# A graph network's edge counts: who evicts the counts and who makes the one-hot rows

### What does this kernel compute?

```python
h = jnp.maximum(_layernorm(x, axis=-1), 0.0)
h = jnp.concatenate([h, node_emb[node_type]], axis=-1)       # 1250 x 896
# three times, each followed by a relu:
xw = jnp.einsum('nd,rde->rne', h, w_rel)                     # 3 relations
msg = xw[edge_type, src]
count = jax.ops.segment_sum(onehot(edge_type), dst, num_segments=num_nodes)
inv = jnp.where(count > 0, 1.0 / jnp.maximum(count, 1.0), 0.0)
msg = msg * inv[dst, edge_type][:, None]
agg = jax.ops.segment_sum(msg, dst, num_segments=num_nodes)
h = agg + h @ w_root + bias
# at the end:
out = x + h
```

### What does the change do?

ScalarE copies each group's counts from PSUM to one of four tiles of two-byte numbers in SBUF (`win_tmp`), and VectorE adds that tile to `counts`. TensorE's bank is free when ScalarE has copied it. ScalarE makes the first source row of each group, VectorE the second and all key rows, GpSimd none. The chunks of the node axis are 416, 416 and 418 columns, so they start at even columns. The rounds in ScalarE's program come one earlier than its source rows did, and the weight split between the two early blocks follows a round of evictions.

```diff
-CHUNKS = ((0, 417), (417, 417), (834, 416))
+CHUNKS = ((0, 416), (416, 416), (832, 418))
...
-            with pool.Fori(0, GROUPS // RING) as it:
...
-                    pool.tensor_scalar(ring_src[0:SUB, slot, 0, :], iota_h[0:SUB, 0:P],
-                                       ring_keys[:, slot:slot + 1], None, ALU.is_equal).then_inc(src_hot, 1)
...
+            def source_square(g, slot):
+
+                nc.scalar.activation(src_squares[:, slot, :], iota_h[0:SUB, 0:P], ACT.Square, scale=-1.0,
+                                     bias=keys_t[:, 1, 0, bass.ds(g, 1)]).then_inc(src_squared, 1)
+
+            def source_row(g, slot):
+
+                act.wait_ge(src_squared, g + 1)
+                act.wait_ge(group_counted, g + RING_CREDIT - RING + 1)
+                nc.scalar.activation(ring_src[0:SUB, slot, 0, :], src_squares[:, slot, :], ACT.Relu, scale=-1.0,
+                                     bias=one[0:SUB]).then_inc(src_hot, 1)
+
+            def evict_round(it, between=None, ahead=True):
+
                 for slot in range(RING):
                     g = it * RING + slot
+                    if ahead:
+                        act.wait_ge(src_hot, g + 1)
+                        source_square(g + RING, slot)
                     if slot == RING - 1 and between is not None:
                         between()
+                    act.wait_ge(group_counted, g + RING_CREDIT + 1)
+                    act.wait_ge(group_added, g + TMP_CREDIT - TMP + 1)
+                    nc.scalar.activation(win_tmp[:, slot % TMP, :], trio[:, 1, slot % 2, 0:WIN_COLS],
+                                         ACT.Copy).then_inc(group_evicted, 1)
+                    if ahead:
+                        source_row(g + RING, slot)
...
                         take_root(0, b, early_accs[b], 0)
                         if b:
+                            for it in range(base, ROUNDS):
+                                evict_round(it, ahead=False)
                             high_h(0, b - 1, early_accs[b - 1])
                         for half in range(2):
+                            if b < EARLY - 1:
+                                evict_round(base + half)
                             split_w(0, b + 1, half, in_before(0, b) + scans(0) * SCAN_INC + (half + 1) * OWN_INC)
-                            if b < EARLY - 1:
-                                source_rows(ahead + half)
...
             def hot_rows(g, slot):
 
                 dve.wait_ge(group_counted, g + RING_CREDIT - RING + 1)
-                for u in range(SUBS - (slot in ACT_SLOTS)):
+                V.tensor_scalar(ring_src[0:SUB, slot, 1, :], iota_h[0:SUB, 0:P],
+                                keys_t[:, 1, 1, bass.ds(g, 1)], None, ALU.is_equal)
+                for u in range(SUBS):
...
-            def add_group(g, bank, first):
-                dve.wait_ge(group_counted, g + RING_CREDIT + 1)
-
-                dve.wait_ge(group_added, g + BANK_CREDIT)
-                add_window(bank, first).then_inc(group_added, 1)
+            def add_group(g, slot, first):
+                dve.wait_ge(group_evicted, g + BANK_CREDIT + 1)
+
+                dve.wait_ge(group_added, g + TMP_CREDIT)
+                add_window(win_tmp[:, slot % TMP, :], first).then_inc(group_added, 1)
...
                     pe.wait_ge(main_hot, g + 1)
-                    pe.wait_ge(src_hot, g + 1 + SRC_CREDIT)
-                    pe.wait_ge(src_hot_b, g + 1 + SRC_B_CREDIT)
-                    if slot in ACT_SLOTS:
-                        pe.wait_ge(act_hot, len(ACT_SLOTS) * it + ACT_SLOTS.index(slot) + 1)
-
-                    pe.wait_ge(group_added, g + BANK_CREDIT - 1)
+                    pe.wait_ge(src_hot, g + 1)
+                    pe.wait_ge(group_evicted, g + BANK_CREDIT - 1)
```

More of the change, by code:

```diff
@@ L47 @@
 BLOCKS = sum(T)
-CHUNKS = ((0, 417), (417, 417), (834, 416))
-CHUNK = 417
+CHUNKS = ((0, 416), (416, 416), (832, 418))
+CHUNK = 418
 BANK = 512
@@ L68 @@
 RING = 4
-ACT_SLOTS = (3,)
+TMP = 4
 FAR_STEPS = 7
@@ L121 @@
 DONE_CREDIT = 1
-SRC_CREDIT = 1
-SRC_B_CREDIT = 1
+TMP_CREDIT = TMP
 SCAN_INC = 2 * 16
@@ L282, in gnn_kernel @@
         src_squares = part[0:SUB, 0:RING * P // 2].bitcast(F16).rearrange("p (s c) -> p s c", s=RING)
+        win_tmp = h_b[:].rearrange("p a k n -> p (a k n)")[
+            :, 2 * N + NODE_TILES * RELS * P:2 * N + NODE_TILES * RELS * P + TMP * WIN_COLS].rearrange("p (s c) -> p s c", s=TMP)
         resid = flat_b[:, 0:2 * NODE_TILES * P].rearrange("p (s j c) -> p s j c", s=2, j=NODE_TILES)
@@ L294, in gnn_kernel @@
         rows_made, rows_kept = sem("rows_made"), sem("rows_kept")
[L295 to L298, removed]
+        main_hot, src_hot = sem("main_hot"), sem("src_hot")
+        src_squared = sem("src_squared")
+        group_counted, group_evicted, group_added = sem("group_counted"), sem("group_evicted"), sem("group_added")
         far_hot, far_counted, far_added = sem("far_hot"), sem("far_counted"), sem("far_added")
@@ L430, in _ @@
             join(2)
-            pool.wait_ge(keys_kept, 2)
-            with pool.Fori(0, GROUPS // RING) as it:
[L435 to L444, removed]
-                    pool.tensor_scalar(ring_src[0:SUB, slot, 0, :], iota_h[0:SUB, 0:P],
-                                       ring_keys[:, slot:slot + 1], None, ALU.is_equal).then_inc(src_hot, 1)
             for n in range(3, 7):
@@ L495, in split_w @@
                 ).then_inc(w_hi, 1)
-            def source_rows(it, between=None):
-                act.wait_ge(src_hot_b, it * RING + SRC_B_CREDIT)
+            def source_square(g, slot):
[6 more added lines that the diff above has]
+                                     bias=one[0:SUB]).then_inc(src_hot, 1)
@@ L508, in source_rows @@
                     if slot == RING - 1 and between is not None:
                         between()
-                    act.wait_ge(src_squared, g + 1)
-                    act.wait_ge(group_counted, g + RING_CREDIT - RING + 1)
-                    row = ring_main[0:SUB, slot, SUBS - 1, :]
-                    if slot in ACT_SLOTS:
-                        nc.scalar.activation(row, iota_h[0:SUB, :], ACT.Abs, scale=-1.0,
-                                             bias=keys_t[:, 0, SUBS - 1, bass.ds(g, 1)]).then_inc(col_far, 1)
@@ L524, in _ @@
+                    act.wait_ge(group_added, g + TMP_CREDIT - TMP + 1)
[3 more added lines that the diff above has]
+                        source_row(g + RING, slot)
             act.wait_ge(scales_ready, w_scaled_at(0))
             split_w(0, 0, 0, OWN_INC)
-            for n in range(ROUNDS_FIRST):
-                source_rows(n)
+            for slot in range(RING):
+                source_square(slot, slot)
@@ L528, in _ @@
+            for slot in range(RING):
+                source_row(slot, slot)
+            evict_round(0)
+            evict_round(1)
             split_w(0, 0, 1, IN0)
-            source_rows(ROUNDS_FIRST)
+            evict_round(2)
             def store(t):
@@ L598, in _ @@
                     for b in range(EARLY):
-                        ahead = ROUNDS_FIRST + b * EARLY_ROUNDS + 1
+                        base = ROUNDS_FIRST + b * EARLY_ROUNDS
                         high_embeddings(b)
@@ L603, in _ @@
                             for bank in range(2):
-                                source_rows(ahead + 2 * jj + bank, lambda: high_message(
+                                evict_round(base + 2 * jj + bank, lambda: high_message(
                                     0, b, 2 * jj + bank, bank, P, early_msgs[b]))
                         for j in range(NODE_TILES - 2, NODE_TILES):
-                            source_rows(ahead + j, lambda: high_message(
+                            evict_round(base + j, lambda: high_message(
                                 0, b, j, j % 2, P if j < NODE_TILES - 1 else LAST_ROWS, early_msgs[b]))
[L609 to L612, removed]
+                        base += NODE_TILES
+                        with act.Fori(base, base + K_TILES[0]) as it:
+                            evict_round(it)
+                        base += K_TILES[0]
                         take_root(0, b, early_accs[b], 0)
                         if b:
+                            for it in range(base, ROUNDS):
+                                evict_round(it, ahead=False)
                             high_h(0, b - 1, early_accs[b - 1])
                         for half in range(2):
+                            if b < EARLY - 1:
+                                evict_round(base + half)
                             split_w(0, b + 1, half, in_before(0, b) + scans(0) * SCAN_INC + (half + 1) * OWN_INC)
-                            if b < EARLY - 1:
-                                source_rows(ahead + half)
                     high_h(0, EARLY - 1, early_accs[EARLY - 1])
@@ L780, in hot_rows, with add_window @@
                 ins.then_inc(main_hot, 1)
-            def add_window(bank, first):
```

(18 more changed lines are left out.)

### What did one profiled run look like?

One profiled execution on the slowest core, in us unless ns is written; L12 is line 12 of the kernel. 1 busy time (PEld: TensorE's weight loads), 2 busy tenths in 40 slices (PEclk: granted clock), 3 DMA queues, 4 the chain that ended last, 5 costly groups with the idle time before them and its releaser, 6 DMA issues.

```text
span 1654.0 us, 28583 instructions
## 1 busy us (share of the span) xinstructions
PE 1537.3 (93%) x8768; PEld 862.3 (52%) x8768; DVE 754.6 (46%) x1326; ACT 415.4 (25%) x742; POOL 160.2 (10%) x420
## 2 busy tenths in 40 slices
PE   1369698999999999999999999999999999999997
PEld 1224253555555555555565656555555655556564
DVE  6879797862434333334434242433333242333323
ACT  5678787012021202111111202020211112011110
POOL 2077776000000000000000000000000000000000
PEclk9669799999999999999999999999999999999998
DMA  6611110011120202020211111020301011020100
GB/s 227 214 39 46 39 39 7 0 38 45 38 63 20 64 18 82 19 63 20 64 31 52 44 38 60 23 63 19 96 3 54 16 54 44 25 69 0 44 15 16
DMA packets 96250, 79.07 MB, mean 48 GB/s; under 512 B 4194, under 2 KB 84720, under 8 KB 96216
## 3 DMA queue, kind: packets, MB, share of 16 engines
q1 hardware_dynamic: 88536, 74.80, 14.5%
q10 hardware_dynamic: 7680, 3.84, 0.8%
HBM read 74.79 MB, written 3.84 MB: 48 GB/s over the span
## 4 chain that ended last, share of the span: by engine, by line
PE 82%; POOL 8%; issue 6%; DVE 2%; ACT 1%; POOLq 0%; DMA 0%; DVEq 0%; SPq 0%
PE trio L1195 37%; PE pair L1140 33%; PE trio L1159 11%; POOL inv L445 5%; POOL inv L444 1%; ACT counts L462 1%; POOL h_b L323 1%; POOL inv L438 1%; DVE inv L956 0%; PE trio L1237 0%; PE trio L1320 0%; POOL inv L436 0%; PE pair L1186 0%; PE trio L1070 0%; DVE counts L784 0%
## 5 line engine op out<-in xcount | busy, mean ns | idle before, releaser
L1195 PE MATMUL trio<-counts,msg 128*128 (+2 forms) x3240 | 579.4, 339 | 0.5 <-DVE inv L952 0.5
L1195 PEld LDWEIGHTS trio<-counts,msg 128*128 (+2 forms) x3240 | 314.5, 97 | 262.0 <-issue 1.8
L1140 PE MATMUL pair<-w_split,h_a 128*128 128x384 f16 (+1 forms) x2340 | 401.0, 327 | 0.0
L1140 PEld LDWEIGHTS pair<-w_split,h_a 128*128 (+2 forms) x2340 | 230.9, 100 | 149.5 <-issue 10.8
L862 DVE SCALAR_TENSOR_TENSOR msg<-pair,sc,msg 128x384 f16<-128x384 f32 (+2 forms) x180 | 111.0, 617 | 430.4 <-ACT msg L551 428.6
L551 ACT ACTIVATE msg<-pair,sc 128x384 f16<-128x384 f32 (+2 forms) x180 | 104.6, 581 | 622.1 <-PE pair L1140 622.1
L965 DVE SCALAR_TENSOR_TENSOR part<-trio,sc,inv 128x417 f32<-128x417 f32 x171 | 111.5, 652 | 303.2 <-PE trio L1195 299.1
L1140 PE MATMUL pair<-w_split,h_b 128*128 128x384 f16 (+1 forms) x1260 | 205.7, 326 | 0.0
L1140 PEld LDWEIGHTS pair<-w_split,h_b 128*128 (+2 forms) x1260 | 126.6, 100 | 78.5
L1159 PE MATMUL trio<-h_a,w_split 128*128 128x417 f16 (+2 forms) x702 | 132.7, 340 | 0.0
L848 DVE SCALAR_TENSOR_TENSOR w_split<-w_raw,sc,w_split 128x2048 f16<-128x2048 f32 (+2 forms) x38 | 76.1, 2002 | 96.2 <-ACT w_split L492 94.6
(11 more groups left out here) (142 smaller groups left out, 707.7 us busy)
## 6 DMA issues: line engine op xcount, KB each, us to landing
w_raw<-in_L_gnn_w_rel_dram SPq DMA_DIRECT2D x39, 384.0 KB, 3.3
w_raw<-in_L_gnn_w_rel_dram SPq DMA_DIRECT2D x57, 256.0 KB, 3.3
w_raw<-in_L_gnn_w_rel_dram SPq DMA_DIRECT2D x39, 192.0 KB, 2.7
msg<-in_L_gnn_w_rel_dram SPq DMA_DIRECT2D x12, 448.0 KB, 5.4
w_raw<-in_L_gnn_w_root_dram SPq DMA_DIRECT2D x13, 384.0 KB, 3.8
w_raw<-in_L_gnn_w_root_dram SPq DMA_DIRECT2D x19, 256.0 KB, 4.6
w_split<-in_L_gnn_w_rel_dram SPq DMA_DIRECT2D x9, 448.0 KB, 5.4
h_b<-in_x_dram SPq DMA_DIRECT2D x6, 576.0 KB
```

The lines of the kernel that those rows point to most:

```text
L1140: last = M.matmul(pair[0:rows, bank, 0:RELS * P], stationary, moving, start=(i == 0), stop=(i == len(passes) - 1))
L1195: last = M.matmul(trio[:, slot, c, 0:cw], msgs[pm][0:rows, bass.ds(j, 1), r * P:(r + 1) * P].rearrange("p j e -> p (j e)"), counts[0:rows, ...
```

### How long did it take before?

| | |
|---|---|
| median of 3 runs | 1656.19 us (1655.89 to 1656.49) |
| time of the profiled execution | 1655.89 us |
| its span in the trace | 1654.0 us |
| TensorE busy | 1537.3 us (93%) |
| VectorE busy | 754.6 us (46%) |
| ScalarE busy | 415.4 us (25%) |
| GpSimd busy | 160.2 us (10%) |
| chain of waits, by line | gathering matmuls L1195 37%, message matmuls L1140 33%, root matmuls L1159 11%, GpSimd source rows L445 5% |

### Faster or slower?

The kernel now needs 0.69% less time.

The changed kernel took 1644.92 us (median of 4 runs, 1643.99 to 1645.93), the kernel before 1656.04 us beside it. The ratio is 0.9931, with a 95% interval of 0.9917 to 0.9945: 0.7% faster, some 11 us.

The account below looks back on a forecast made before the run. ScalarE's work per group, through the loop over two PSUM banks, was to bound the counting rounds. Terms of +15, +13, +4 and +2 us made +34 us: 1689 us predicted, range 1672 to 1706.

Parts of the forecast that it names:

- ScalarE's price of a group: In the counting, Square 0.32, Relu 0.35 and eviction 0.55 us: 1.22 us a group, 4.9 us a round, on the path.
- The root rounds, +15 us: The 14 counting rounds with the root product, 3.82 us each before, were each to take 1.1 us more.
- the message rounds, +13 us: The 20 counting rounds with messages, 4.8 us each before, were each to take 0.65 us more.
- The split of the weights behind a round of evictions, +4 us: Between the two early blocks, the weight split was to come behind a whole round of evictions, costing 4 us.
- the last round behind the root's eviction, +2 us: At the counting's end, the last round was to wait for the root's eviction of 1.85 us, costing 2 us.
- The first three rounds stay.: The first three rounds of the counting were to take as long as before, adding nothing.
- The new chunk borders leave the matmul columns the same.: The chunks of 416, 416 and 418 columns were to leave the matmul columns unchanged; no time was given for them.
- The strongest other way: In the counting, ScalarE overlaps to about 0.9 us a group, TensorE alone sets message rounds: 1648 us; faster in all 0.07.

### Why was the prediction wrong?

It forecast 34 us more (1656 + 34 is 1690 us; it wrote 1689); the kernel became some 11 us faster. The main cause of the measured outcome is the new chunk borders, which the prediction set at nothing: put alone into the kernel before, they brought 1648.91 us (0.37%), and the part behind the counting fell from 1372.6 to 1365.6 us. The new counting with the old borders took 1651.78 us (0.27%).

Where the forecast was off is another matter. Between +34 us and the -9.8 us of the two traces lie 44 us: 32 of them lie in the rounds, whose terms were ScalarE's price of a group, 7 in the part that the borders made shorter and 5 at the start. Step by step:

**ScalarE's price of a group.** The prediction gave a Square 0.32, a Relu 0.35 and an eviction 0.55 us, 1.22 us in all. This is the term that was mis-sized: the trace after shows steps of 0.29, 0.29 and 0.35 us, 0.93 us in all. The small instructions were priced by busy time over count, which came out above their steps. The eviction was sized by the duration of a message eviction that stood alone, 0.58 us for 384 columns, and that eviction also scales by a value per partition. The kernel before held a better row, three evictions to two bytes one behind the other, each a Relu without a scale (ScalarE's timeline):

```profile
49.12 1.31 ACT L482 ACTIVATE h_a<-trio 128x512 f16<-128x512 f32 x3
```

These are 1250 columns in 1.31 us, about 1.05 ns a column with everything, which would have priced 360 columns at 0.38 us, an estimate. The Trainium skill, in "ScalarE: Activation LUTs", section "What ACT_TABLE_LOAD costs", gives 0.186 us and 0.833 ns for each element to an instruction whose scale and bias are immediates, and an overlap of some 0.093 us between neighbours: estimates of 0.49 us for an eviction of 360 columns and 0.39 us from one start to the next. The trace has 0.46 us from start to end and 0.35 us from start to start, so it comes near, and the measurement decides.

**The root rounds, +15 us, and the message rounds, +13 us.** Both terms were that price times the rounds. At 0.93 us a group a round is 3.74 us, just under the 3.82 us that GpSimd set before, and the first seven root rounds up to the root's eviction took 27.3 us in both traces: +0. In the message rounds ScalarE no longer set the pace; TensorE was busy for 48.62 of 49.37 us in the first ten, and the two stretches of ten became 1.3 and 2.4 us shorter. That ScalarE's work per group would set the time at the forecast price was right: with every eviction made twice, so that a group cost 1.29 us, the kernel took 1689.8 us. That this is so near the forecast time is in part luck, as that kernel also has the gains of the borders and of the earlier start.

**VectorE.** The prediction expected it to get somewhat faster and to stay below ScalarE. It did: its add fell from 0.525 to 0.396 us and its 360-column row from 0.295 to 0.267 us, and in the first root rounds it was busy for 23.25 of 25.00 us where ScalarE was for 24.65. Whether the add gains by reading two-byte numbers from SBUF or by GpSimd's silence was not tried apart.

**The split of the weights behind a round of evictions, +4 us, and the last round behind the root's eviction, +2 us.** Both came: 19.1 us instead of 15.0 from the root's eviction to the second embeddings, and 1.8 us in the last stretch, where TensorE waited 1.92 us for a group's eviction.

**"The first three rounds stay."** They did not: the first count began 4.0 us earlier, and the three rounds ended 5.2 us earlier. Before, GpSimd stood between its copy at 79.72 us and its first gate, a tiny multiply, at 86.92 us, with nothing that the profile shows, and the first count waited for GpSimd's source row. With this late start put back into the kernel after, the first count came at 87.28 us and the counting ended 2.3 us later, at 280.66 us; the kernel took 1649.81 us. This head start pays most of the counting's gain. The wait stood in the chain of the kernel before as "issue" ahead of GpSimd's rows, and the prediction gave it no term. TensorE's granted clock is not behind it, although it differed between the two traces (0.64 from 41 to 83 us and 0.50 from there to the first embeddings before, 1.00 in both after): in the trace of the kernel with every eviction made twice it was 0.63 and 0.50 there, and the first count came at 83.50 us.

**"The new chunk borders leave the matmul columns the same."** True, and yet 180 gathering matmuls went from 32.13 to 31.82 us. The columns were not the whole cost; where the moving operand, the row of `counts`, starts was part of it. From start to start, a matmul whose chunk begins at column 0 took 176.2 ns in every kernel, with 416, 417 or 418 columns; the second chunk took 179.3 ns from column 417, and with the same 416 columns 178.7 ns from 418 and 175.8 from 416. In the gathering, the rows of `counts` are 1264 columns apart, so that with borders at 416 and 832 every operand starts at a multiple of 16 columns (32 bytes) within the table. With even borders at 418 and 834, 180 matmuls took 32.09 us and the part behind the counting 1371.3 us, nearly as before. In the root products the rows of the operand are 1250 columns apart, so most starts are no such multiples under either borders, and these gained only 0.03 us per 54 matmuls. The runs show that the start does it, that the chunk's width does not, and that an even start is not enough; why such a start costs more is not shown.

**The strongest other way.** The prediction named small ScalarE instructions overlapping to about 0.9 us a group, for 1648 us. This came: 0.93 us a group. The time that goes with it, the counting alone with the old borders, was 1651.78 us; that the whole change came out below 1648 us is the borders' doing, which this way did not have.

### What carries over to other kernels?

Price an instruction that will stand in a full queue by the steps between starts of its own kind in a row, the same source, output type and scale, and not by the duration of one that stands alone. When a diff also moves borders or offsets of what TensorE streams, look at what multiples the starts are, in every matmul that uses them: a small change that runs through the whole dense part can outweigh the large one. And look at what an engine does just before it takes up its share of a loop; giving that share away may win part of that time by itself.

### What did the runs show of the hardware?

What a matmul cost TensorE depended on where its moving operand starts: for the 1250 columns of three chunks the gathering took, from start to start, 533.8 ns with chunks from 0, 417 and 834, 533.2 ns from 0, 418 and 834, and 528.5 ns from 0, 416 and 832, all at a granted clock of 1.00, which is 2.4 GHz. The Trainium skill, "TensorE: Matmul & The Clock Gate", section "Wait — 56ns, not 53.3ns?", gives columns over 2.4 GHz and about 2.5 ns for each matmul: an estimate of 528.3 ns for the three. The trace with 416 and 832 agrees within 0.3 ns; the other two are 5.5 and 4.9 ns above it.

GpSimd stood about 7 us between the second maximum over the partitions and its next multiply (6.95, 6.82 and 7.00 us in three traces), and 9.39 us where a multiply came directly behind the first maximum; a copy in between went at once. A multiply made behind the first maximum did not spare the wait behind the second. The Trainium skill, "GPSIMD Engine Reference", section "2.1 Instruction dispatch", tells of about 6 us for loading code on the first call of a freshly loaded kernel, with no instruction in the profile. That is near the size, and a price that comes back behind a maximum would fit a load; no run here shows that it is one.
